# Attention and quantised FFN on one core: another order of the prologue, of the slots and of the end

## The edit

Prologue and group 0 get a list of their own (`EARLY`, `GROUP_0`, `GROUP_0_MAX`): the first scores come ahead of the projections of groups 2 and 3 but for one, row maxima of the first two heads go to their rows head by head, and a slot of group 0 takes the tiles that the list names. In all later groups a slot's order is scores, maximum, PV, scratch, where it was scores, scratch, maximum, PV. The inputs are laid out by the host so that each load has long rows, weights come in two loads, tables are built by GpSimd and VectorE, the first rotation goes by tiles. The FFN weights are dequantised on ScalarE, scaled on GpSimd, and get the LoRA product in slots 10 and 11 of group 0. The next batches' x is normalised on ScalarE, with factor and shift from GpSimd. Batch 0's FFN blocks run in groups 1 to 3 instead of 0 to 2. The loop over batches is unrolled. The last head's PV, turn, output projection and store go in two halves of the rows, and the output projection there gives rows of tokens without a last turn.

```diff
+GROUP_0 = {0: [("proj", 2, 1)], 1: [("proj", 2, 2)], 2: [("proj", 2, 3)], 3: [("proj", 3, 0)], 4: [("proj", 3, 1)],
+           5: [("proj", 3, 2)], 6: [("maxrow", 0, 1), ("turn", 1, 0)], 7: [("proj", 3, 3), ("turn", 1, 1)],
+           8: [("turn", 1, 2)], 9: [("xn_turn", 1)], 10: [("lora", 0)], 11: [("lora", 1)], 13: [("turn", 2, 0)],
+           14: [("maxrow", 1, 0), ("turn", 2, 1)], 15: [("turn", 2, 2)]}
+GROUP_0_MAX = {0: [(0, 6), (0, 7)], 2: [(0, 8), (0, 9)], 3: [(0, 10), (0, 11)], 4: [(0, 12), (0, 13)],
+               5: [(0, 14), (0, 15)], 8: [(1, 0), (1, 1)], 9: [(1, 2)], 10: [(1, 3)], 11: [(1, 4), (1, 5)],
+               12: [(1, 6), (1, 7)], 13: [(1, 8)], 14: [(1, 9), (1, 10)], 15: [(1, 11), (1, 12)]}
...
+        EARLY = [("xn_turn", 0)] + [("proj", g, t) for g in range(2) for t in range(NT)]
+        EARLY += [("proj", 2, 0), ("turn", 0, 1), ("turn", 0, 0)]
+        EARLY += [use for s in range(SLOTS) for use in GROUP_0.get(s, [])]
+        early = {use: Use(n) for n, use in enumerate(EARLY)}
...
-        def batches(eng, body):
-
-            body("first", 0)
-            with eng.Fori(1, B - 1) as b:
-                body("mid", b)
-            body("last", B - 1)
-
-        FFN_LOADS = 3 + D // QG + FB + 3
+        def batches(body):
+
+            for b in range(B):
+                for g in range(1 if b == 0 else 0, GROUPS):
+                    body(b, g)
...
+            load_x(0)
+            load(ident[:], identity, ident_in)
+            load(w_qkv[:, 0, :], w_proj[:, 0, :], w_in[0])
+            load(tab_sb, tables, tab_in)
+            load(w_sb, norm_w, tab_in)
+            load(w_qkv[:, 1:KV, :], w_proj[:, 1:KV, :], w_in[1])
+            load(la[0], lora_a[:, 0:4, :], ffn_in)
+            load(la[1], lora_a[:, 4:2 * FB, :], ffn_in)
+            load(lb, lora_b_t, ffn_in)
+            load(q_int, qweights, ffn_in)
...
+            load_x(1)
...
+            pool.wait_ge(rotated_ready, 1)
+            rotate(1, last_two(1), 1, squares_done=True)
+            pool.wait_ge(deq, 1)
+            nc.gpsimd.tensor_tensor(deq_w, deq_w, scale_rep, ALU.mult).then_inc(deq, 1)
+            next_xn(1)
+            rotate(2, last_two(2), 0, squares_done=True)
+            rotate(3, last_two(3), 1, squares_done=True)
...
+            def normalise_x(b):
+
+                act.wait_ge(ln_shifted, b)
+                for t in range(NT):
+                    rows, tile = x_tok[b][:, t, :], b * NT + t
+                    last = nc.scalar.activation(rows, rows, ACT.Identity, bias=ln_shift[:, tile:tile + 1],
+                                                scale=ln_rs[:, tile:tile + 1])
+                last.then_inc(xn_tok_ready, 1)
+
...
+            for s in range(SLOTS):
+                score_tile(0, 0, s)
+                for use in GROUP_0.get(s, []):
+                    if use[0] == "proj":
+                        pe.wait_ge(w_lo_ready, use[1] + 1)
+                        project(early[use], use[1], use[2])
+                    elif use[0] == "turn":
+                        turn_heads(early[use], use[1], use[1] % 2, use[2])
+                    elif use[0] == "maxrow":
+                        max_row_turn(early[use], use[1], use[1], use[2])
+                    elif use[0] == "xn_turn":
+                        pe.wait_ge(xn_tok_ready, 2)
+                        turn4(early[use], lambda t: x_tok[1][:, t, :])
+                    elif use[0] == "lora":
+                        lora(use[1])
+                for m, tile in GROUP_0_MAX.get(s, []):
+                    if m == 0:
+                        first_max_tile(tile)
+                    elif tile < MAX_HI:
+                        max_tile_hi(1, tile, 3)
+                    else:
+                        max_tile(m, tile)
+                if s == 1:
+                    first_max_row(1)
+                if s >= NT:
+                    pv_tile(s // NT - 1, 0, s // NT - 1, s % NT)
...
+            def body(b, g):
+                n = b * GROUPS + g
+                for s in range(SLOTS):
+                    score_tile(n, g, s)
+                    tiles = max_tiles(b, g, s)
+                    for m, tile in tiles[0:1]:
+                        max_tile(m, tile)
+                    hd = s // NT - 1
+                    if hd >= 0:
+                        pv_tile(n * HG + hd, g, hd, s % NT)
+                    else:
+                        pv_tile(n * HG - 1, (g + 3) % GROUPS, HG - 1, s % NT)
+                    for m, tile in tiles[1:]:
+                        max_tile(m, tile)
+                    for what, arg, u in uses_at(b, g, s):
+                        scratch_work(b, g, what, arg, u)
+
+            batches(body)
...
+            end_turn(0)
+            end_out(0, 0)
+            end_turn(1)
+            end_out(0, 1)
+            for part in range(2):
+                end_out(1, part).then_inc(end_out_full, 1)
...
-            dve.wait_ge(ffn_in, 16 * FFN_LOADS)
-            nc.vector.tensor_scalar(deq_w, q_int, 1.0 / 7.5, -1.0, ALU.mult, ALU.add).then_inc(deq, 1)
-            dve.wait_ge(deq, 1)
-            nc.vector.tensor_tensor(deq_w, deq_w, scale_rep, ALU.mult).then_inc(deq, 1)
...
-                        if kind == "first" and s == 13 and g < B - 1:
-                            x_norm(g + 1)
```

More of the change, by code:

```diff
@@ L54 @@
[L54 to L78, removed]
+           11: ("out_turn", 1), 12: ("turn", 2), 13: ("out", 0), 14: ("ffn2", 0)}
@@ new lines, in block_of, with scratch_uses @@
+def block_of(b, g):
+    f = g - 1 if b == 0 else g
+    return f if 0 <= f < FB else None
+def scratch_uses(b, g, s):
+    uses = [SCRATCH[s]] if s in SCRATCH else []
+    if (b, g) == (0, 1):
+        if s == 0:
+            uses = []
+        elif s == ROW_1_SLOT:
+            uses.append(("maxrow", 1))
+    if s == 15:
+        if b == 0 and g in (1, 2):
+            uses.append(("xn_turn", g + 1))
+        elif b > 0 and g == 0:
+            uses.append(("final", b - 1))
+        elif (b, g) == (B - 1, GROUPS - 1):
+            uses.append(("final", b))
+    last = b == B - 1
+    absent = {
+        "ffn1": block_of(b, g) is None, "ffn_turn": block_of(b, g) is None, "ffn2": block_of(b, g) is None,
+        "turn": last and g >= 2, "proj": last and g >= 1,
+    }
+    return [use for use in uses if not absent.get(use[0]) and not (last and g == 3 and use == ("maxrow", 0))]
@@ L81, with max_tiles, __init__ @@
+def max_tiles(b, g, s):
+    n = b * GROUPS + g
+    if n == 1:
+        twice = sum(t < s for t in MAX_TWICE_1)
+        first = n * SLOTS + MAX_DONE_0 + s + twice
+        tiles = [first, first + 1] if s in MAX_TWICE_1 else [first]
+    else:
+        tiles = [(n + 1) * SLOTS + s]
+    return [(i // SLOTS, i % SLOTS) for i in tiles if i < B * GROUPS * SLOTS]
 class Use:
-    def __init__(self, number, batches_before, per_batch):
+    def __init__(self, number):
         self.bank = number % 2
-        self.before = number // 2 + batches_before * (per_batch // 2)
+        self.before = number // 2
@@ L168, in attention_ffn @@
         x_in = [sem(f"x_in{b}") for b in range(B)]
-        w_in = sem("w_in")
+        ident_in = sem("ident_in")
+        w_in = [sem(f"w_in{i}") for i in range(2)]
         w_o_in = sem("w_o_in")
@@ L247, in attention_ffn @@
[L247 to L263, removed]
+        tab_sb = spare[:, 768:1280].rearrange("p (c t d) -> p c t d", c=2, d=DH)
+        w_sb = spare[:, 1280:1536].rearrange("p (n s d) -> p n s d", n=2, d=DH)
+        act_t = y_tok[:].rearrange("p t d -> p (t d)")
+        o_tok1 = o_tok[1][:].rearrange("p a b -> p (a b)")
@@ new lines, in attention_ffn @@
+        early = {use: Use(n) for n, use in enumerate(EARLY)}
+        later, plan = {}, {}
+        for b in range(B):
+            for g in range(GROUPS):
+                for s in range(SLOTS):
+                    for use in scratch_uses(b, g, s) if b or g else ():
+                        later[b, g, use] = Use(len(EARLY) + len(later))
+                        plan.setdefault((b, g, s), []).append(use + (later[b, g, use],))
+        epi = [Use(len(EARLY) + len(later) + n) for n in range(3)]
@@ L265, in full, with uses_at, scratch_at @@
+        def uses_at(b, g, s):
+            return plan.get((b, g, s), [])
+        def scratch_at(b, g, kind, arg=0):
+            return later[b, g, (kind, arg)]
         def full(eng, u):
@@ L294, in load, with load_x @@
                 sp.dma_start(dst, src).then_inc(s, 16)
-            for b in range(B):
+            def load_x(b):
                 load(x_tok[b], x[b].rearrange("(t p) d -> p t d", p=P), x_in[b])
[L298 to L309, removed]
@@ new lines, in _ @@
+            copy_hi(0, 0)
+            copy_hi(0, 1)
+            place_first(0, max_first[:])
+            place_first(1, max_row[0][0:NT, :])
+            load_x(2)
+            load_x(3)
+            place_max(early["maxrow", 0, 1], 0, 1)
+            copy_hi(1, 0)
+            copy_hi(1, 1)
+            read(sp, early["lora", 1])
```

(245 more changed lines are left out.)

716 lines of the change are left out of this document (323 added, 393 removed).

## What the kernel has to compute

```python
xn = layernorm(x)
out = x + attention(xn) + ffn(xn)
# attention, for each of 4 groups (4 query heads that share one key and value head)
q, k = rope(rms_norm(xn @ Wq.T) * q_w), rope(rms_norm(xn @ Wk.T) * k_w)
att = softmax(q @ k.T) @ (xn @ Wv.T)          # then @ Wo.T over all heads
# FFN, three times; w = (qweights / 7.5 - 1) * scales, repeated 16 times, + lora_b @ lora_a
h = linear(gelu(layernorm(linear(h, 2 * i)) * gamma + beta), 2 * i + 1) + h
```

## Baseline

| | us |
|---|---|
| median of three runs | 643.79 |
| profiled execution: its time | 641.36 |
| profiled execution: its span | 639.6 |
| TensorE busy | 577.7 (90%) |
| VectorE busy | 406.8 (64%) |
| ScalarE busy | 309.9 (48%) |
| GpSimd busy | 285.9 (45%) |

### One profiled run, no edit

One profiled execution on the slowest core, in us unless ns is written; L12 is line 12 of the kernel. 1 busy time (PEld: TensorE's weight loads), 2 busy tenths in 40 slices (PEclk: granted clock), 3 DMA queues, 4 the chain that ended last, 5 costly groups with the idle time before them and its releaser, 6 DMA issues.

```text
span 639.6 us, 10352 instructions
## 1 busy us (share of the span) xinstructions
PE 577.7 (90%) x3682; PEld 513.0 (80%) x3682; DVE 406.8 (64%) x782; ACT 309.9 (48%) x599; POOL 285.9 (45%) x161
## 2 busy tenths in 40 slices
PE   3126898998989999999999999999999999999996
PEld 3124686987969999898979989898989998889895
DVE  4078887675693576766674656766666766656522
ACT  4103473563733446474744446464645464555441
POOL 1077996091460555546470927455453747000000
PEclk9655997896985999999997989999999999999998
DMA  4231101000000010001000100001000100010000
GB/s 96 77 90 33 35 1 33 17 19 1 16 18 18 1 35 16 18 19 35 17 18 18 35 20 4 19 15 34 17 18 18 34 17 18 18 34 1 19 1 16
DMA packets 18259, 15.51 MB, mean 24 GB/s; under 512 B 5792, under 2 KB 16160, under 8 KB 18208
## 3 DMA queue, kind: packets, MB, share of 16 engines
q1 hardware_dynamic: 18208, 14.82, 10.2%
HBM read 5.25 MB, written 1.05 MB: 10 GB/s over the span
## 4 chain that ended last, share of the span: by engine, by line
PE 79%; DVE 8%; DMA 3%; POOL 3%; issue 2%; ACT 2%; SPq 1%; DVEq 0%; ACTq 0%; POOLq 0%
PE pv_ps L621 33%; PE score_ps L611 11%; PE score_ps L612 9%; PE max_ps L595 9%; PE scratch_ps L570 7%; DMA probs<-k_w 3%; PE scratch_ps L720 2%; PE scratch_ps L576 1%; PE scratch_ps L577 1%; PE scratch_ps L578 1%; DVE h L777 1%; DVE q_split L801 1%; PE scratch_ps L731 1%; SPq L294 1%; DVE neg_max L807 1%
## 5 line engine op out<-in xcount | busy, mean ns | idle before, releaser
L621 PEld LDWEIGHTS pv_ps<-v_one,probs 128*128 128x128 f32 x2048 | 280.2, 200 | 16.4 <-issue 3.1
L488 ACT ACTIVATE probs<-score_ps 128x512 f32<-128x512 f32 x256 | 152.7, 596 | 248.2 <-PE score_ps L612 247.5
L621 PE MATMUL pv_ps<-v_one,probs 128*128 128x65 f32 x2048 | 267.5, 276 | 0.0
L807 DVE TENSOR_REDUCE neg_max<-max_ps 128x1 f32<-128x512 f32 x256 | 173.2, 687 | 69.3 <-PE max_ps L595 66.4
L611 PE MATMUL score_ps<-q_split,k_hi 128*128 128x512 f32 x256 | 126.3, 493 | 1.2 <-issue 1.2
L595 PE MATMUL max_ps<-k_hi,q_split 128*128 128x512 f32 x256 | 120.2, 478 | 5.2 <-DVE neg_max L807 3.9
L612 PE MATMUL score_ps<-q_hi,k_lo 65*128 65x512 f32 x256 | 104.0, 406 | 0.0
L411 POOL TENSOR_TENSOR rotated<-raw 128x1280 f32<-128x1280 f32 x15 | 35.0, 2332 | 149.9 <-ACT v_one L458 149.9
L595 PEld LDWEIGHTS max_ps<-k_hi,q_split 128*128 128x128 f32 x256 | 51.0, 200 | 19.4 <-DVE neg_max L807 6.8
L801 DVE TENSOR_TENSOR q_split<-scratch_ps,q_hi 64x512 fp32r<-64x512 f32 x64 | 44.1, 689 | 20.9 <-ACT q_hi L472 20.3
L421 POOL TENSOR_TENSOR rms_rs<-sum_eps,minus_half 128x20 f32<-128x20 f32 x15 | 53.1, 3541 | 1.1
(11 more groups left out here) (100 smaller groups left out, 651.1 us busy)
## 6 DMA issues: line engine op xcount, KB each, us to landing
q_split<-q_hi SPq DMA_DIRECT2D x32, 256.0 KB, 3.0
out_tok<-x SPq DMA_DIRECT2D x5, 256.0 KB, 3.1
out<-out_tok SPq DMA_DIRECT2D x4, 256.0 KB, 3.2
xn_t<-wq SPq DMA_DIRECT2D x1, 512.0 KB, 4.6
h<-x SPq DMA_DIRECT2D x2, 256.0 KB, 22.4
o_tok<-wo SPq DMA_DIRECT2D x1, 512.0 KB, 4.0
q_hi<-max_row SPq DMA_DIRECT2D x32, 4.0 KB
probs<-qweights SPq DMA_DIRECT2D x1, 384.0 KB, 10.8
```

What stands on the lines that cost most here:

```text
L488: nc.scalar.activation(probs[s // NT % 2][:, s % NT, :], score_ps[s % 2][:], ACT.Exp).then_inc(exp_done, 1)
L621: last = nc.tensor.matmul(pv_ps[hd % 2][:, c * 65:(c + 1) * 65], probs[hd % 2][:, kc, c * P:(c + 1) * P], v_one[slot][:, kc, :], start=(kc ...
L807: nc.vector.tensor_reduce(neg_max[slot][:, s:s + 1], max_ps[s % 2][:], AX.X, ALU.max, negate=True).then_inc(max_done, 1)
```

## Expected

TensorE was taken to bound the kernel from the first score on, so gains come where it waits or runs slowed: 29 + 1 + 12 + 4 + 3 = 49 us, 643.8 to 595 us, 578 to 612 in eight of ten cases.

## On the chip

New time over old: 0.8897, so faster.

The changed kernel takes 565.68 us (median of ten runs, 562.93 to 569.3 without one of 1,891 us, which is not explained), the kernel before 643.23 us beside it (630.94 to 648.65). The ratio is 0.8897, 95% interval 0.8841 to 0.8954. Forecast were 595 us, 578 to 612. The kernel before spreads by itself: its executions lie between 621 us at a mean granted clock of 0.954 and 650 us at 0.915, the traced one took 641.36 us, and all ratios are taken against its faster ones only, so stages of the traces carry the argument. Its lowest time of all, 620.99 us, is still 52 us above 569.3.

What follows compares the result with a forecast made beforehand.

Steps and rivals of the forecast that it cites:

- The beginning: Stretch up to the first score: it comes at about 37 instead of 66 us, a gain of 29 us.
- the LoRA product's wait: TensorE's 20.6 us wait ahead of the first head turns, until the last small FFN load; claimed to leave the path.
- maxima head by head with fewer projections in front: Before group 0's scores: one projection of group 2 instead of four, six maximum tiles instead of twelve; 8 us, an estimate.
- Groups 1 and 2: Batch 0, 41 us each at clock 0.87: next x's normalisation moves from VectorE to ScalarE, 6 us a group, 12 together.
- group 3: Batch 0's group after groups 1 and 2: the forecast sum holds no gain for it.
- The loop's back edge: Around the back edge of the loop over batches: unrolling may return 4 us, an estimate.
- Groups at full clock: From 222 to 324 us, three groups of 34 us, TensorE always busy at clock 1.00: the change can hardly shorten them.
- Group 0: Inherits seven projections, ten maximum tiles and three GpSimd rotations; left at about 39 us against 40, 1 us in the sum.
- the end: Kernel's last 14 us, with 7.76 us of work: shrinks by 3 us when cut in halves.
- The three GpSimd rotations in a row: Group 0: rotations one behind the other, part of its inherited load; GpSimd and VectorE holding it up was the slower case.
- The way to a slower kernel: Group 0 held up to 60 us, twelve later groups 38 us instead of 34; ends near 660 us; slower 0.02.

## Review

### Why the prediction was wrong

The direction was right and the gain too small: 49 us were forecast, the spans differ by 78.0 us (639.6 to 561.6), and 565.68 us lies below the range of 578 to 612. The main causes of the measured gain are two. The six short-piece loads of the norm weights no longer hold up the beginning: replaced by one load in the kernel before, they brought the first score 19.1 us sooner. And the next batches' x no longer passes through VectorE beside GpSimd: moved to ScalarE in the kernel before, it gave 22.6 us in groups 1 to 3 alone (122.54 to 99.92), and put back on VectorE in the changed kernel it cost 30.6 us, by the traces 16.4 in groups 1 to 3 and 16.8 in group 0, where its place was chosen for that run.

These two sizes are those of the traces. Whole times show less: the ratios are 0.9912 with the one load and 0.9895 with x on ScalarE, about 1% each, though the medians fell by 22 and 23 us (from 640.52 to 618.34 and 617.47). The kernel before also had an execution of 619.2 us of span at a mean clock of 0.954, with about 57 us at half clock (an estimate, 2 x 0.046 x 619.2), where the traced one had 101, 82 of them in the prologue and groups 1 to 3. No execution like it was traced, so how much the two causes cost there stays open.

The 29.0 us that the forecast lacks are spread: 5.5 at the beginning, 3.4 in group 0, 2.3 in groups 1 and 2, 6.3 in group 3, 6.0 in groups 7 and 8, 5.3 in the other groups and 0.2 at the end.

- **The beginning, forecast 29 us, 20.6 of them by taking away the LoRA product's wait, came to 34.5 us for another reason.** This step failed in its mechanism, and that the two figures lie close is luck. With the LoRA product moved behind the first turns the first score started at 66.03 us instead of 66.04: TensorE waited 27.77 us for the first rotation instead. That rotation needed the tables, and the tables the last norm-weight load, which landed at 30.4 us. The chain of waits of the page before had it: it names that load with 3% of the span, and the LoRA product nowhere among its costliest pieces. A wait's length says how long an engine stood, not what taking it away gives. The one load moved the first turn from 46.59 to 27.65 us, and cut the LoRA product's wait to 0.3 us as well; the changed kernel has the first turn at 22.50, and the first score 9.0 us behind it instead of 19.4. These last 5 and 10 us (rotation by tiles, and maxima head by head with fewer projections in front, for which 8 us were forecast) were only compared in the two traces and not tried alone.
- **Groups 1 and 2, forecast 12 us, gave 14.3, and group 3, forecast nothing, gave 6.3.** The mechanism was right: VectorE's 3.7 to 5.5 us for four tiles, a wait of TensorE of 2 to 2.7 us, then half clock; at two of the three waits what came last by the trace was a later piece of VectorE's list, held up behind the tiles. Group 3 was a term put at nothing. The stretch cut for it, 188 to 222 us, began inside group 2 and was 34 us long like a group at full clock, so that only its granted clock of 0.71 told of the loss, and that was passed over. From score to score group 3 is 190.58 to 229.98, 39.4 us, with the half clock of batch 3's x in it. Four tiles take so long because of GpSimd's rotation: seven of the twelve tiles took 335 to 346 ns, the other five 2,484 to 2,923, each until a rotation operation of GpSimd beside it had ended. The Trainium skill, page "SBUF — State Buffer", section "Who interferes with whom", says that such a VectorE operation can need a port pair that it shares with GpSimd, and that one of the two then stands still for a whole instruction; by that rule the five slow tiles and the unhindered 481 ns on ScalarE are what is to be expected, and the traces agree.
- **The loop's back edge, forecast 4 us, is worth 1.5 to 5, but groups 7 and 8 gave 10.0 us.** With the loop alone written out these groups took 66.47 us, and other kernels with the loop 68.00 to 71.68. The traced execution of the kernel before had 74.46 us: some 5 us of it came with half clock behind a wait of 1.0 us for VectorE's row maximum in group 7, which is not the loop's. The last 2.0 us, to 64.50, came with the other changes; 0.9 of them went when the old slot order was put back.
- **Groups at full clock, forecast hardly to be shortened, gave 5.3 us** (groups 4 to 6 and 9 to 14). With the old slot order in the changed kernel 4.5 us came back in these nine groups. A stretch that shows TensorE busy for 102.00 of 102 us could still be shortened, by about 0.5 us a group; where within a slot the time went is not shown.
- **Group 0, forecast 1 us, gave 4.4, and the end, forecast 3, gave 3.2.** The three GpSimd rotations in a row did not hold group 0 up (TensorE busy for 36.11 of 36.99 us). Neither was tried alone.
- **The way to a slower kernel** (group 0 at 60 us, later groups at 38) did not come: group 0 took 36.99 us, and the groups from 2 to 14 30 to 34 us each.

### What to carry to other kernels

Before a long wait is counted as gain, see what the same engine would wait for next, and follow the chain of waits back from there: here taking away the longest wait alone was worth nothing, and a load with 3% of the chain 19 us. Where TensorE is the limit, price a wait of 2 us with the half clock behind it, and cut stages at the same instruction in every group. Read the granted clock of a stretch beside its length, as a full-length stretch can hide half clock. When a small operation on VectorE takes three times its usual time on average, look at single ones and at what GpSimd does beside them, and try ScalarE.

### What the runs showed of the hardware that was not expected

- Waits of TensorE of 2.0 us (at 144 us) and 2.7 us (near 105 and 187 us) were each followed by 10 to 20 us at 1.2 GHz, in which TensorE was busy throughout; gaps of 1.2 us were followed by it in one execution (371 us of the kernel before) and not in another (344 us of the kernel with one load). The Trainium skill, page "TensorE: Matmul & The Clock Gate", section "What's actually happening", tells of two clock states, 1.2 and 2.4 GHz, set by how busy the engine has been; the two levels agree with the rows, but with the old slot order in the changed kernel the clock fell to 1.2 GHz from 56 to 73 us, with TensorE busy for 4.00 of 4 us in each of the two windows ahead of it.
- Among six loads of norm weights in short pieces one of 16 KB took 21.0 us to land, and two loads of 256 KB behind them on the queue 22.4 us; with one load of the same 320 KB in place of the six the latter took 4.3 us. The Trainium skill, page "DMA: Bandwidth & Descriptors", section "Why small descriptors are slow (HBM only)", gives a fixed cost for each packet and descriptor; with some 2,000 packets fewer under 512 B these x loads took 18 us less, which agrees in direction.
- Four tiles of one and the same VectorE operation took 346, 340, 339 and 2,923 ns one behind the other (from 99.92 us of the kernel before): the first three ran beside a GpSimd power over 20 elements, the fourth until the end of a rotation operation over 1,280 elements.
